# Attention operands sent by two queues in order of making; expert routing from scores, with fixed first blocks and result fetching by tile

## The diff under test

Choices are made from the raw scores, and the softmax moves behind the token list. Ranks and counts come from bf16 matmuls with 16 bit masks, and a token's K slots are the largest of its row of slots. Every expert owns a first block in fixed order (the first 60 of 64 in layer 3, all in the others), so that its weights are fetched without the owner list; further blocks of full experts follow behind. The unused blocks to fill begin later (`FEWEST`): 8 turns of the loop are left to fill in layer 3 instead of 16, 4 in layer 0 and one in layer 2. ScalarE stores the normalized rows. Results are fetched token tile by token tile, after all blocks are stored. In attention, SyncE sends the first batch in the order in which parts are made; ScalarE sends the other three batches of the first two chunks, and SyncE those of the last two.

```diff
-    FEWEST = K * T // P // GROUP
-    GONE = -2.0
+    OWN = E if E <= ahead else E - GROUP
+    RUNNING = max(OWN, ahead)
+    FEWEST = max(K * T // P, E, RUNNING + GROUP) // GROUP
+    GONE, NONE = -3e38, -2e38
+    CHOSEN = float(1 << 14)
...
-            sp.wait_ge(m.h_ready, TILES * (n + 1))
-            sp.dma_start(h_rows.rearrange("(t p) d -> p t d", p=P), m.h[:]).then_inc(h_stored, 16)
-            with sp.Fori(FEWEST, GROUPS) as i:
-                sp.dma_start(y_groups[bass.ds(i, 1)].rearrange("o b p d -> p (o b) d"),
-                             m.h[:, 0:GROUP, :]).then_inc(filled, 16)
-            groups = group_count(sp)
-            def step(base, s, first, last):
-                e = sp.value_load(owners[0:1, bass.ds(base + s, 1)], min_val=0, max_val=E - 1)
...
+            for b in range(min(OWN, ahead)):
+                fetch(b // GROUP * GROUP, b % GROUP, True, b)
+            sp.wait_ge(m.h_ready, TILES * (n + 1))
+            with sp.Fori(FEWEST, GROUPS) as i:
+                sp.dma_start(y_groups[bass.ds(i, 1)].rearrange("o b p d -> p (o b) d"),
+                             m.h[:, 0:GROUP, :]).then_inc(filled, 16)
+            for b in range(ahead, OWN):
+                fetch(b // GROUP * GROUP, b % GROUP, False, b)
+            groups = group_count(sp)
+            for b in range(OWN, ahead):
+                owned(b // GROUP * GROUP, b % GROUP, True)
+            with sp.Fori(RUNNING // GROUP, groups) as i:
                 for s in range(GROUP):
-                    step(g * GROUP, s, True, False)
-            with sp.Fori(ahead // GROUP, groups) as i:
-                for s in range(GROUP):
-                    step(i * GROUP, s, False, False)
+                    owned(i * GROUP, s, False)
...
-            pool.wait_ge(last_ready, 1)
-            pool.sem_inc(may_gather, 1)
-            for c in range(K):
-                if c < K - 1:
-                    last = pool.value_load(last_block[0:1, c:c + 1], min_val=0, max_val=BLOCKS - 1)
-                for s in range(GROUP):
-                    pool.wait_ge(y_stored[s], ((last + GROUP - s) >> 2 if c < K - 1 else groups) * 16 + 16)
-                    pool.sem_inc(may_gather, 1)
-                for t in range(TILES):
-                    q = c * TILES + t
-                    if q >= BACKS:
-                        pool.wait_ge(accumulated, q - BACKS + 1)
-                    nc.gpsimd.indirect_dma_start(
-                        back[q % BACKS], None, y_rows, bass.IndirectOffsetOnAxis(ap=slot_index[:, c, t:t + 1], axis=0)).then_inc(
-                            back_loaded[q % BACKS], 16)
+            for s in range(GROUP):
+                pool.wait_ge(y_stored[s], groups * 16 + 16)
+                pool.sem_inc(may_gather, 1)
+            for q in range(K * TILES):
+                t, c = divmod(q, K)
+                if q >= BACKS:
+                    pool.wait_ge(accumulated, q - BACKS + 1)
+                nc.gpsimd.indirect_dma_start(
+                    back[q % BACKS], None, y_rows, bass.IndirectOffsetOnAxis(ap=slot_index[:, c, t:t + 1], axis=0)).then_inc(
+                        back_loaded[q % BACKS], 16)
...
+                for t in range(TILES):
+                    ins = nc.tensor.matmul(counts, lhsT=ones16[:], rhs=goes[:, t, :], start=(t == 0), stop=(t == TILES - 1))
+                ins.then_inc(counted, 1)
+                flat = goes[:].rearrange("p t e -> p (t e)")
+                nc.tensor.matmul(rank, lhsT=earlier16[:], rhs=flat, start=True, stop=False)
+                for t in range(TILES - 1):
+                    nc.tensor.matmul(rank[:, (t + 1) * E:].rearrange("p (t e) -> p t e", e=E), lhsT=ones16[:],
+                                     rhs=goes[:, t, :].unsqueeze(1).to_broadcast([P, TILES - 1 - t, E]), start=False, stop=False)
+                nc.tensor.matmul(rank, lhsT=chosen16[:], rhs=flat, start=False, stop=True).then_inc(counted, 1)
...
-            pe.wait_ge(latest_ready, 1)
-            for c in range(K):
-                ins = nc.tensor.matmul(latest_rows[:, c * P:(c + 1) * P], lhsT=latest[:, c:c + 1], rhs=m.ident[:], start=True,
-                                       stop=True)
-            ins.then_inc(latest_turned, 1)
...
+            act.wait_ge(m.h_ready, TILES * (n + 1))
+            act.dma_start(h_rows.rearrange("(t p) d -> p t d", p=P), m.h[:]).then_inc(h_stored, 16)
...
+            nc.vector.tensor_copy(probs[:, :, 0:routed], logits[:, :, 0:routed]).then_inc(copied, 1)
...
+            nc.vector.tensor_scalar(goes[:], rest[:, :, 0:routed], GONE, None, ALU.is_equal).then_inc(goes_ready, 1)
+            dve.wait_ge(counted, 1)
+            o.link(dve, nc.vector.tensor_scalar(blocks[:], counts, 1.0 / P, -(P + 1) / (2.0 * P), ALU.mult, ALU.add))
+            o.link(dve, nc.vector.tensor_scalar(blocks[:], blocks[:], ROUND, None, ALU.add))
+            o.link(dve, nc.vector.tensor_scalar(blocks[:], blocks[:], ROUND, 0.0, ALU.subtract, ALU.max))
+            o.link(dve, nc.vector.tensor_tensor_scan(ends[:], blocks[:], blocks[:], float(E), ALU.add, ALU.max))
...
-                o.link(dve, nc.vector.tensor_tensor(before[:, t + 1, :], before[:, t, :], goes[:, t, :], ALU.add))
-            dve.sem_inc(goes_ready, 1)
-            o.link(dve, nc.vector.tensor_tensor(combine[:, :, 0:routed], probs[:, :, 0:routed], goes[:, :, 0:routed],
-                                                ALU.mult))
...
-            pick(slots, slot)
...
+                o.mark(nc.vector.max(tops[:, t, :], slots[:, t, :]))
+            o.wait(dve)
+            o.link(dve, nc.vector.tensor_scalar(slot[:], tops[:, :, 0:K].rearrange("p t k -> p k t"), CHOSEN, None, ALU.subtract))
...
+            nc.vector.tensor_tensor(probs[:, :, 0:routed], probs[:, :, 0:routed],
+                                    row[:].unsqueeze(2).to_broadcast([P, TILES, routed]), ALU.subtract).then_inc(less_max, 1)
+            dve.wait_ge(exps, 1)
...
-                c, t = divmod(q, TILES)
+                t, c = divmod(q, K)
                 dve.wait_ge(back_loaded[q % BACKS], q // BACKS * 16 + 16)
                 if c:
-                    dve.wait_ge(accumulated, (c - 1) * TILES + t + 1)
+                    dve.wait_ge(accumulated, q)
...
-    SPANS = ((0, 1), (1, 2), (2, 4))
+    FIRST, OTHERS, SECOND, LAST = (0, 1), (1, 4), (1, 2), (2, 4)
+    EARLY = KD
...
-        for span in range(len(self.SPANS)):
-            for i, (x, c) in enumerate(self.order):
-                if span == 0 and x == 1:
-                    sp.wait_ge(self.ones_ready, 1)
-                last = i == 2 * KD - 1
-                made = ((self.high, i + 1), (self.middle, i + 1), (self.last_split, 1) if last else (self.split, i + 1))
-                for part in range(3):
-                    if span == 0:
-                        sp.wait_ge(*made[part])
-                    self.load(sp, span, i, part)
+        hi, mid, low = self.HIGH, self.MIDDLE, self.LOW
+        for i, part in ((0, hi), (0, mid), (1, hi), (0, low), (1, mid), (2, hi), (1, low), (2, mid), (3, hi), (2, low), (3, mid),
+                        (3, low)):
+            self.wait_part(sp, i, part)
+            self.send(sp, self.FIRST, i, part, self.first_loaded[self.order[i][1]])
+        for span, loaded in ((self.SECOND, self.second_loaded), (self.LAST, self.last_loaded)):
+            for i in range(self.EARLY, 2 * KD):
+                for part in (hi, mid, low):
+                    self.send(sp, span, i, part, loaded)
+    def send_others(self, act, i):
+        for part in (self.HIGH, self.MIDDLE, self.LOW):
+            self.wait_part(act, i, part)
+            self.send(act, self.OTHERS, i, part, self.others_loaded)
...
-            elif i % self.heads == 0:
-                for span, loaded in zip(self.SPANS, self.loaded):
-                    if b == span[0]:
-                        pe.wait_ge(loaded, 16 * KD * 2 * len(self.Q_PARTS))
+            elif i == self.heads:
+                pe.wait_ge(self.others_loaded, 16 * self.EARLY * len(self.Q_PARTS))
+                pe.wait_ge(self.second_loaded, 16 * (2 * KD - self.EARLY) * len(self.Q_PARTS))
+            elif i == 2 * self.heads:
+                pe.wait_ge(self.last_loaded, 16 * (2 * KD - self.EARLY) * len(self.Q_PARTS))
...
+                if 1 <= i <= a.EARLY:
+                    a.send_others(act, i - 1)
```

More of the change, by code:

```diff
@@ L653, in experts @@
     row = sb(tag + "row", [P, TILES])
-    goes = sb(tag + "goes", [P, TILES, E])
-    before = sb(tag + "before", [P, TILES + 1, E])
-    number = sb(tag + "number", [P, TILES, E])
+    goes = sb(tag + "goes", [P, TILES, E], BF16)
+    tops = sb(tag + "tops", [P, TILES, 8])
+    earlier16, ones16, chosen16, owners_diag = (
+        sb(tag + s, [P, P], BF16) for s in ("earlier16", "ones16", "chosen16", "owners_diag"))
     slots = sb(tag + "slots", [P, TILES, E])
     picked = [sb(tag + f"picked{i}", [P, TILES, E]) for i in range(2)]
-    over = sb(tag + "over", [P, E, TILES])
```

(140 more changed lines are left out.)

23 lines of the change are left out of this document (7 added, 16 removed).

## The program it belongs to

```python
# layer 3 experts: E=64, K=4   (layer 0: E=16, K=6; layer 2: E=8, K=2 and a shared expert)
probs = softmax(x @ gate_weight.T)
top_v, top_i = top_k(probs, K)
top_v = top_v / clip(top_v.sum(-1, keepdims=True), 1e-12)     # layers 2 and 3
combine = zeros((T, E)).at[arange(T)[:, None], top_i].add(top_v)
for w1, w2, we in experts:
    gate, up = split(x @ w1.T, 2)
    out += (silu(gate) * up @ w2.T) * we[:, None]
# attention: layer 1 (16 heads of 16, causal) and layer 3 (32 heads of 8, cross)
q, k = rope(x @ wq), rope(ctx @ wk)
out = softmax(q @ k.T / sqrt(dk)) @ v @ wo
```

## Where the time went without the edit

| | before |
|---|---|
| time, median of 3 | 1852.35 us (1851.95 to 1859.09) |
| the profiled execution | 1850.69 us, span 1848.8 us, granted clock 0.82 |
| PE / DVE / ACT / POOL busy | 61% / 60% / 26% / 33% |
| DMA | 190.28 MB, mean 103 GB/s |
| expert blocks run, layers 0, 2, 3 (one gather each) | 56, 20, 64 |

### Profiler output for the unedited kernel

One profiled execution on the slowest core, in us unless ns is written; L12 is line 12 of the kernel. 1 busy time (PEld: TensorE's weight loads), 2 busy tenths in 40 slices (PEclk: granted clock), 3 DMA queues, 4 the chain that ended last, 5 costly groups with the idle time before them and its releaser, 6 DMA issues. The chain is left out here.

```text
span 1848.8 us, 22737 instructions
## 1 busy us (share of the span) xinstructions
PE 1120.6 (61%) x5644; PEld 705.6 (38%) x5644; DVE 1112.6 (60%) x1872; ACT 474.2 (26%) x881; POOL 607.4 (33%) x646
## 2 busy tenths in 40 slices
PE   5325555997085952551696802798947548837880
PEld 2201234775044720111454602576624214435660
DVE  5759975445364548998876596320438538574444
ACT  2143311221022552320211100343212226602320
POOL 0017622445631104652100074033232222204555
PEclk9669975999597976995898856798968669977995
DMA  6023427995317021421000011224410450068883
GB/s 220 1 94 127 146 69 201 321 317 183 88 31 108 4 94 46 149 79 68 1 0 1 1 11 34 85 84 144 131 45 5 71 63 4 3 211 248 271 258 104
DMA packets 139800, 190.28 MB, mean 103 GB/s; under 512 B 34800, under 2 KB 103554, under 8 KB 139084
## 3 DMA queue, kind: packets, MB, share of 16 engines
q1 hardware_dynamic: 106956, 139.76, 26.2%
q0 software_dynamic: 12608, 31.26, 5.9%
q10 hardware_dynamic: 20160, 18.36, 3.0%
HBM read 140.97 MB, written 35.45 MB: 95 GB/s over the span
## 5 line engine op out<-in xcount | busy, mean ns | idle before, releaser
L1539 DVE TENSOR_REDUCE l3x_neg<-psum 128x2 f32<-128x512 f32 x128 | 80.9, 683 | 58.0 <-PE psum L1411 58.0
L462 PE MATMUL psum<-l0s_conv_out,w_ident 128*128 128x512 f32 x128 | 65.0, 632 | 83.5 <-DVE l0s_conv_out L559 83.5
L462 PE MATMUL psum<-l1s_conv_out,w_ident 128*128 128x512 f32 x128 | 65.0, 632 | 83.5 <-DVE l1s_conv_out L559 83.5
L160 POOL TENSOR_SCALAR rstd<-moments 128x4 f32<-128x4 f32 x24 | 6.5, 272 | 320.1 <-DVE moments L143 320.1
L172 PE MATMUL psum<-w_ident,h 128*128 128x128 f32 x144 | 31.5, 405 | 127.0 <-DVE h L150 127.0
L1514 ACT ACTIVATE l3x_work<-psum 128x512 f32<-128x512 f32 x128 | 72.4, 598 | 84.1 <-PE psum L1433 83.8
L428 POOL TENSOR_TENSOR l1s_xpad<-l1s_du,l1s_bc 128x1024 f32<-128x1024 f32 x32 | 75.3, 2355 | 32.5 <-DVE psum L555 32.3
L428 POOL TENSOR_TENSOR l0s_xpad<-l0s_du,l0s_bc 128x1024 f32<-128x1024 f32 x32 | 75.3, 2354 | 32.5 <-DVE psum L555 32.3
L184 ACT ACTIVATE hT<-psum 128x512 f32<-128x512 f32 x40 | 21.7, 594 | 231.8 <-PE psum L172 191.1
L982 PE MATMUL psum<-l0f_w_in,l0f_xT 128*128 (+1 forms) x224 | 78.0, 472 | 0.1
L172 PEld LDWEIGHTS psum<-w_ident,h 128*128 128x128 f32 x144 | 26.6, 210 | 132.4 <-DVE h L150 120.8
(11 more groups left out here) (643 smaller groups left out, 3181.4 us busy)
## 6 DMA issues: line engine op xcount, KB each, us to landing
l0f_w_in<-in_l0f_w_in SPq DMA_DIRECT2D x56, 352.0 KB
l0s_bc<-l0s_scratch SPq DMA_DIRECT2D x16, 1024.0 KB, 5.1
l1s_bc<-l1s_scratch SPq DMA_DIRECT2D x16, 1024.0 KB, 5.1
l3f_w_in<-in_l3f_w_in SPq DMA_DIRECT2D x64, 192.0 KB
l0f_w_down<-in_l0f_w_down SPq DMA_DIRECT2D x56, 176.0 KB
l2f_w_in<-in_l2f_w_in SPq DMA_DIRECT2D x24, 352.0 KB
l3f_y_rows<-h SPq DMA_DIRECT2D x16, 512.0 KB, 7.2
l3f_y_rows<-l3f_y ACTq DMA_DIRECT2D x64, 128.0 KB
```

What stands on the lines that cost most here:

```text
L462: ins = nc.tensor.matmul(m.pair(2 + c)[:, cols], lhsT=m.ident[:], rhs=rhs[:, cols], start=start, stop=stop, skip_group_check=True)
L1539: ins = nc.vector.tensor_reduce(self.neg[k % 2][:, :, hl], bank[:, 0:self.keys].rearrange("p (q k) -> p q k", q=self.maxima), AX_X, ALU.ma ...
```

## A guess before measuring

The prediction gave five changed stages each its own limit, mainly serial routing, gathers, weight issue and packed-part waits. Gains summed as 18 - 6 + 5 + 3 + 2 = 22 us, giving 1830 us, with 1810 to 1851 at 8 in 10.

## On the chip

Change in run time: +1.4%.

The changed kernel takes 1879.79 us (1873.45 to 1882.01) against 1852.15 us in the same comparison: ratio 1.0137, 95% interval 1.0117 to 1.0158. It is slower by 1.4%. Its profiled execution took 1882.69 us, span 1880.9 us, granted clock 0.805; it moved 185.53 MB instead of 190.28. The blocks run are again 56, 20 and 64. The kernel before scatters by itself: of its 13 executions beside the first four experiments ten took 1852 to 1860 us and three 1834 to 1838, for a reason that no run shows.

What follows compares the result with a forecast made beforehand.

Steps and rivals of the forecast that it cites:

- late fetching: Layers 0 and 3 experts: result gathers wait for the last block, costing about 17 us and 10 us.
- I estimate 10 us saved: Layer 3 experts, scores to first gather: the 34.75 us serial chain loses operations, saving 10 us.
- I estimate 18 us saved here: Layer 3 experts, 64 blocks at 1.9 us each: early weights and half the fills save 18 us.
- its own two marks: Layer 3 experts: the landing at 1682.12 and the last store at 1803.58, between which the 64 blocks run.
- Shorter routing and earlier weights return about 11 us: Layer 0 experts: about 11 us back against fetching that begins about 17 us later; net 6 us lost.
- Layer 3 attention, 3 us gained: Layer 3 attention: 3 us gained, stated without its own derivation.
- Layer 1 attention, 5 us gained: Layer 1 attention: one queue fewer removes most of 12.6 us waiting, ScalarE's issues delay first values; 5 us gained.
- Layer 2 was forecast 2 us faster: Layer 2 experts: 2 us gained, stated without its own derivation.

Runs made afterwards that it cites:

- the first four experiments: Changed kernel with layer 0 results fetched by choice (1865.19 us), fills on ScalarE (1868.69) or ScalarE's sends moved (1872.28); kernel before with late fetching alone (1886.82).

## Review

### Why the prediction was wrong

The forecast was 1830 us, 22 us faster; the change is 28 us slower. The main cause is late fetching: all result gathers wait until every block is stored. Put alone into the kernel before, it took 1886.8 us beside 1855.3 (+31.6). With early fetching put back into the changed kernel, in layer 0 alone, the layer 0 experts took 15.9 us less, and the whole 1865.2 us instead of 1879.8. The forecast had this cost, at 27 us. What failed are the gains that it set against it: 28 us in routing and loop of layer 3, 11 in layer 0 and 8 in attention. In their place came 8.7 us, 3.7 us and a loss of 13.4.

- **Late fetching was priced right**: 17 us in layer 0 and 10 us in layer 3 were forecast, because GpSimd issues one result gather per 1.25 us and no longer does so beside the last blocks. From the issue of the last block's store to the end of the stage it took 15.6 and 11.3 us longer.
- **"I estimate 10 us saved" for layer 3 routing** was right as work and wrong as time. From the first operation on the scores to the first gather the chain fell from 34.75 to 23.1 us, but the first expert product stayed 51.8 us behind the start of the stage. The change moved the fills of unused blocks behind the early weights, and the forecast did not ask who waits for them: ScalarE does, 17.0 us in layer 3 and 11.6 us in layer 0. With the fills on ScalarE's queue the first product of layer 3 came 10.2 us earlier.
- **"I estimate 18 us saved here" for the layer 3 block loop** was too large: from the first product to the last store it fell by 8.7 us, from 124.2 to 115.5. The forecast took gathers and weight issue for what held the loop. But between its own two marks, 121.5 us apart, TensorE was busy for 105.2 us, so little over 16 us of waiting could be removed at all. After the change TensorE was busy for 105.4 of 116.0 us, and 8.9 us of its waits there were still waits for gathered rows (11.2 before). That these gathers stayed slow because stores and weights shared the DMA engines (289 GB/s and 92% busy in the second quarter, 145 GB/s in the last) was not tested.
- **"Shorter routing and earlier weights return about 11 us" in layer 0**: 3.7 us came, 3.0 up to the first product and 0.7 in the loop, with ScalarE's wait for the fills in between. With the fills on ScalarE's queue the stage fell by another 7.9 us. The loop had nothing to give: TensorE was busy for 142.5 of its 143.4 us before.
- **Layer 3 attention, 3 us gained**, had the wrong sign: +10.6 us. The forecast said, for attention in general, that ScalarE's issues would delay the first values, and left out that their bytes go ahead of the first batch. In layer 3, 12 sends of 192 KB were issued before the last chunk was split; the first score product came 74.6 us after the start of the stage instead of 46.2. With these sends moved behind the copies of v it was back at 46.2 us, and the stage at 217.6 us (217.9 before the change). Of the 28 us between, 13 had passed when the last send that the product needs was issued, for the most part because ScalarE's split of the last chunk stood behind ScalarE's sends, and 15 went between that issue and the product (23.5 us instead of 8.2). TensorE's waits for later rows shrank from 31.9 to 14.8 us, so 10.6 us remained. The size is uncertain: with the same code the stage took 221.9 to 228.5 us in three profiled executions. The Trainium skill, "DMA: Bandwidth & Descriptors", section "Issuing engines are not separate DMA queues", says that transfers of all issuing engines run on the same DMA engines and that a second issuer saves only the issuing; the trace agrees: with both issuers sending, the copies ran at 82 GB/s while the first batch was awaited (1478 to 1503 us), and with SyncE alone, before the change, at 70 (1456 to 1510).
- **Layer 1 attention, 5 us gained**, lost 2.8. The wait for packed parts, 12.6 us, was to go for the most part. It rose to 18.1 us, and the wait for the rows behind it from 6.2 to 9.0, while a wait of 4.8 us for ScalarE went. Moving ScalarE's sends did not help here: the stage rose to 168.6 us. Why the wait grew stays open.

Layer 2 was forecast 2 us faster and moved by 0.2. The other seven stages took 3.9 us longer; 2.9 of these lie in two of them, with the same code as before, in every profiled execution of the changed kernel and its variants, and not in the kernel before with late fetching. The cause was not explored.

The sum failed where terms that lay behind a new wait, or in a loop that TensorE filled, were counted as gains, while late fetching, which nothing hid, came in full. With results fetched by choice, fills on ScalarE's queue and the layer 3 sends moved, the rest of the change took 1838.2 us beside 1858.3. Against the kernel before, the experts of layers 0 and 3 were then 6.1 and 5.0 us faster. Another 9.9 us lie in layer 3 attention, where the first product came no sooner than before, so that this part of the gain is unexplained.

### What to carry to other kernels

When the order of transfers on a queue changes, list for each transfer who waits for it, also those that were always early; an item that moves to the end of the queue can become the new start of the stage. Before a gain in a loop is priced, compare it with the idle time of the loop's busiest engine. A serial issuer with a fixed price per item should begin as soon as its first input is ready: 14 us of gathers beside layer 0's loop cost that loop next to nothing (143.4 us with them, 142.7 without), and behind it they cost their full length. A second queue for later data can delay the first data: filling it only after the first data had been sent brought the first product of layer 3 attention 28 us forward, but in layer 1, where one wait then grew to 23.4 us, the stage took 5.9 us longer.

### What the runs showed of the hardware

The price of an issue is not fixed: six sends of 192 KB held ScalarE for 5.30 us the first time and for 9.15 us the second, while the DMA engines were 53% busy (1456 to 1478 us), and its next activation stood 8.21 us behind them. Between 1456 and 1503 us the packed copies of both issuers together averaged 68 to 82 GB/s, while the expert loops reached 289 GB/s. The packed copies move rows of 512 to 1536 bytes from 128 partitions of one SBUF tile into 8 partitions of another. Whether the size, SBUF at both ends or the few target partitions set this rate was not tried.

In layer 3 attention the granted clock was at its lower level (0.50, 1.2 GHz) in the 25 us in which TensorE stood idle for the first batch, and still averaged 0.50 in the 40 us of scores behind them, with TensorE busy for 24.5 us of these; it came back to 1.00, the level of 2.4 GHz, only after that.
